# Graph transformer layer: edge counts scattered into two DRAM tables with a chain of waits each, then added by one DMA

## The chip, the cores and the metric

The kernel runs on one core of a Trainium2 chip. The metric is the device time of one execution in microseconds, lower is better. Before the change the median of three runs is 3432.76 us.

## The reference, cut to what matters

The layer takes 1250 nodes of 768 features and 20,000 edges (`src`, `dst`, with `dst` sorted). It normalizes the nodes, runs three graph attention layers and a linear-attention mixer on them, adds both to the input, and runs a feed-forward block with dense attention on the sum. Only the graph attention layers use the edges:

```python
loops = jnp.arange(N, dtype=edge_index.dtype)
src = jnp.concatenate([edge_index[0], loops])
dst = jnp.concatenate([edge_index[1], loops])
x1 = jax.nn.relu(x @ W_ah + b_ah)
xs = [jax.nn.relu(gat_conv(x1, src, dst, W, a_s, a_d, b)) for ...]
...
e = jax.nn.leaky_relu(as_n[src] + ad_n[dst], NEG_SLOPE)      # in gat_conv
m = jax.ops.segment_max(e, dst, num_segments=N)
p = jnp.exp(e - m[dst])
s = jax.ops.segment_sum(p, dst, num_segments=N)
```

The kernel doesn't walk the edges in these layers. It turns the list into a dense table of 1250 x 1250 float32 counts (cell = source * 1250 + destination, 6.25 MB in DRAM), and the attention layers multiply by the counts.

## The kernel before, in words

The program is a row of stages, `front`, `mix`, `lift`, `graph`, `join`, `route`, `attend`, `tail`. Each stage is one block, and all engines meet at the end of a block: no engine starts the next stage before the slowest one has finished this one. 1250 nodes are 10 tiles of 125 partitions.

**`front` (L127 to L341)** normalizes the nodes, transposes them and makes the mixer's values. SyncE (SP) loads the nodes, the edges and the weights, waits for a tile of zeros that GpSimd (POOL) fills at L192, and writes it over the count table with five DMAs of 1220.7 KB (L181) and one short one (L182). It waits at L184 until the table is clear. The edges stand as 125 partitions x 160 columns. For each column TensorE and VectorE compare the 125 cell numbers with each other, so that an edge which repeats a cell within its column sends its count to the first one (`g.edge_add`, the count to add) and goes itself to a spare cell behind the table (`g.edge_cell`, where to add it). After that no cell is named twice within one column.

**`mix` (L358 to L724)** is the mixer. TensorE, ScalarE and VectorE go through six pairs of heads and then through ten tiles of the output product (L556, L570). SP loads the weights `wk` and `wq` of the next pair (L427, L429), and stores the ten result tiles (L432), the last when VectorE has copied it (L723). Beside this, on POOL alone, `scatter_counts` (L344) adds the counts to the table: 160 indirect DMAs, one for each column of edges (L351), each of 125 elements of 4 bytes. Two columns can name the same cell, and the DMA reads, adds and writes. So each DMA waits until the one before has landed:

```python
if b > 0:
    e.wait_ge(g.scattered, 16 * b)
```

After the last one POOL waits for it to land (L354), and only then reaches the end of the block. POOL has nothing else in `mix` but four short memsets.

**`lift` (L728)** is the next block. SP first issues the loads of this stage's weights (L781 to L791), TensorE starts its product at L844 when the first weights are there, and the table is read from L799 on, one tile of 610.4 KB at a time. `graph` (L1000) reads it once more at L1053. Both use `g.table`.

SP, ScalarE and POOL issue DMAs, each on its own queue (q1, q10 and q0 in the profile); an accumulating or indirect DMA goes through POOL's.

Of the kernel before, what the change touches and what calls it, by code (L numbers as in the profile page):

```python
# [26 lines left out]
ALU = mybir.AluOpType  # L27
# [3 lines left out]
N, D = 1250, 768  # L31
T, NT = 125, 10
# [17 lines left out]
CELLS = N * N  # L50
# [41 lines left out]
def weight_view(w):  # L92
    return w.rearrange("(k p) n -> p k n", p=128)
# [7 lines left out]
def node_view(x):  # L101
    return x.rearrange("(t p) d -> p t d", p=T)
# [24 lines left out]
def front(nc, g):  # L127

    with ExitStack() as ctx:
# [12 lines left out]
        zeros = sb("fr_zeros", [T, 2 * N])  # L142
# [28 lines left out]
        with nc.Block() as block:  # L171
            @block.sync
            def _(sp):
                sp.dma_start(x[:], node_view(g.x)).then_inc(x_in, 16)
                sp.dma_start(srci[:], g.src.rearrange("(p b) -> p b", p=T)).then_inc(e_in, 16)
                sp.dma_start(dsti[:], g.dst.rearrange("(p b) -> p b", p=T)).then_inc(e_in, 16)
                sp.dma_start(wv[:], weight_view(g.mix_Wv)).then_inc(wv_in, 16)
                sp.wait_ge(zeroed, 1)
                cells = g.table[0:CELLS].rearrange("(q p r) o -> q p (r o)", p=T, r=2 * N)
                for q in range(NT // 2):  # L180
                    sp.dma_start(cells[q], zeros[:]).then_inc(g.table_sem, 16)  # L181
                sp.dma_start(g.table[CELLS:CELLS + T], zeros[:, 0:1]).then_inc(g.table_sem, 16)  # L182

                sp.wait_ge(g.table_sem, g.TABLE_ZERO)  # L184

# [157 lines left out]

def scatter_counts(e, g, blocks):  # L344


    for b in blocks:

        if b > 0:
            e.wait_ge(g.scattered, 16 * b)  # L350
        e.indirect_dma_start(out=g.table, out_offset=bass.IndirectOffsetOnAxis(  # L351
            ap=g.edge_cell[:, b:b + 1].bitcast(U32), axis=0), in_=g.edge_add[:, b:b + 1], in_offset=None,
            compute_op=ALU.add, bounds_check=CELLS + T - 1).then_inc(g.scattered, 16)
    e.wait_ge(g.scattered, 16 * (blocks[-1] + 1))  # L354

def mix(nc, g, blocks):  # L358
# [4 lines left out]
    with ExitStack() as ctx:  # L363
# [51 lines left out]
        with nc.Block() as block:  # L415
# [20 lines left out]
            @block.gpsimd  # L436
            def _(e):
                e.memset(ones2[:], 1.0).then_inc(pset, 1)
                e.memset(halves[:], 0.0).then_inc(pset, 1)
                e.wait_ge(pset, 2)  # L440
                e.memset(halves[0:DH, 0:DH], 0.5).then_inc(pset, 1)
                e.memset(halves[DH:128, DH:128], 0.5).then_inc(pset, 1)
                e.wait_ge(pset, 4)
                scatter_counts(e, g, blocks)
# [1884 lines left out]
def graph_transformer_layer(  # L2329
    nc: bass.Bass,  # L2330
    x: bass.AP,
    src: bass.AP,
    dst: bass.AP,
    gnn_W_ah: bass.AP,
    gnn_b_ah: bass.AP,
    gnn_W0: bass.AP,
    gnn_a_src0: bass.AP,
    gnn_a_dst0: bass.AP,
    gnn_b0: bass.AP,
    gnn_W1: bass.AP,  # L2340
    gnn_a_src1: bass.AP,
    gnn_a_dst1: bass.AP,
    gnn_b1: bass.AP,
    gnn_W2: bass.AP,
    gnn_a_src2: bass.AP,
    gnn_a_dst2: bass.AP,
    gnn_b2: bass.AP,
    gnn_W_out: bass.AP,
    gnn_b_out: bass.AP,
    mix_Wq: bass.AP,  # L2350
    mix_Wk: bass.AP,
    mix_Wv: bass.AP,
    mix_Wo: bass.AP,
    mix_proj: bass.AP,
    ffn_q_w: bass.AP,
    ffn_q_b: bass.AP,
    ffn_k_w: bass.AP,
    ffn_k_b: bass.AP,
    ffn_ao_w: bass.AP,
    ffn_ao_b: bass.AP,  # L2360
    ffn_recipe: bass.AP,
    ffn_ctx_pat: bass.AP,
    ffn_basis_emb: bass.AP,
    ffn_basis_A: bass.AP,
    ffn_vout_w: bass.AP,
    ffn_vout_b: bass.AP,
    ffn_up_w: bass.AP,
    ffn_up_b: bass.AP,
    ffn_down_w: bass.AP,
    ffn_down_b: bass.AP,  # L2370
    ffn_n1_g: bass.AP,
    ffn_n1_b: bass.AP,
    ffn_n2_g: bass.AP,
    ffn_n2_b: bass.AP,
    out: bass.AP,
):
    g = Env()
    g.x = x
    g.src = src
    g.dst = dst  # L2380
    g.gnn_W_ah = gnn_W_ah
    g.gnn_b_ah = gnn_b_ah
    g.gnn_W0 = gnn_W0
    g.gnn_a_src0 = gnn_a_src0
    g.gnn_a_dst0 = gnn_a_dst0
    g.gnn_b0 = gnn_b0
    g.gnn_W1 = gnn_W1
    g.gnn_a_src1 = gnn_a_src1
    g.gnn_a_dst1 = gnn_a_dst1
    g.gnn_b1 = gnn_b1  # L2390
    g.gnn_W2 = gnn_W2
    g.gnn_a_src2 = gnn_a_src2
    g.gnn_a_dst2 = gnn_a_dst2
    g.gnn_b2 = gnn_b2
    g.gnn_W_out = gnn_W_out
    g.gnn_b_out = gnn_b_out
    g.mix_Wq = mix_Wq
    g.mix_Wk = mix_Wk
    g.mix_Wv = mix_Wv
    g.mix_Wo = mix_Wo  # L2400
    g.mix_proj = mix_proj
    g.ffn_q_w = ffn_q_w
    g.ffn_q_b = ffn_q_b
    g.ffn_k_w = ffn_k_w
    g.ffn_k_b = ffn_k_b
    g.ffn_ao_w = ffn_ao_w
    g.ffn_ao_b = ffn_ao_b
    g.ffn_recipe = ffn_recipe
    g.ffn_ctx_pat = ffn_ctx_pat
    g.ffn_basis_emb = ffn_basis_emb  # L2410
    g.ffn_basis_A = ffn_basis_A
    g.ffn_vout_w = ffn_vout_w
    g.ffn_vout_b = ffn_vout_b
    g.ffn_up_w = ffn_up_w
    g.ffn_up_b = ffn_up_b
    g.ffn_down_w = ffn_down_w
    g.ffn_down_b = ffn_down_b
    g.ffn_n1_g = ffn_n1_g
    g.ffn_n1_b = ffn_n1_b
    g.ffn_n2_g = ffn_n2_g  # L2420
    g.ffn_n2_b = ffn_n2_b
    g.out = out
    g.TABLE_ZERO = 16 * (NT // 2 + 1)
    scratch = lambda n, s: nc.dram_tensor(n, s, F32, kind="Internal").ap()
    g.table = scratch("edge_table", (CELLS + T, 1))
    g.mix_out = scratch("mixer_out", (N, D))
    g.rows, g.uv = scratch("score_rows", (2 * GI, N)), scratch("score_uv", (2 * GI, N))
    g.h = scratch("gnn_h", (GI, N, GC))
    g.node = scratch("gnn_nodes", (N, GL * D))
    g.xj, g.y_dram, g.v_dram = (scratch(n, (N, D)) for n in ("residual", "normed_residual", "values"))  # L2430
    g.sem = lambda n: nc.alloc_semaphore(name=n)
    keep = lambda scope, n, s, d=F32: scope.enter_context(nc.sbuf_tensor(n, s, d))
    with ExitStack() as whole:
        g.ident = keep(whole, "ident", [128, 128])

        with nc.cleanup_on_exit(), ExitStack() as gnn:
            g.table_sem, g.scattered = g.sem("table_zeroed"), g.sem("scattered")
            g.asad, g.as02 = keep(gnn, "asad", [T, NT, 2 * GI]), keep(gnn, "as02", [T, NT, GI])
            with ExitStack() as first:
                g.edge_add, g.edge_cell = keep(first, "edge_add", [T, EB]), keep(first, "edge_cell", [T, EB], I32)  # L2440
                with ExitStack() as values:
                    g.xnT = keep(values, "xnT", [128, KT, N])
                    g.v = keep(values, "mix_v", [T, NT, MH * (DH + 1)])
                    front(nc, g)
                    mix(nc, g, range(EB))
                lift(nc, g)
            graph(nc, g)
        with nc.cleanup_on_exit(), ExitStack() as ffn:

            g.y = g.ao = keep(ffn, "y", [T, NT, D])  # L2450
            g.stats = keep(ffn, "stats", [T, NT, 12])
            join(nc, g)
            with ExitStack() as attention:

                g.nTh, g.nTl = keep(attention, "normed_high", [128, KT, N], F32R), keep(attention, "normed_low", [128, KT, N], F32R)
                route(nc, g)
                attend(nc, g)
            tail(nc, g)
# [22 lines left out]
```

## Time and profile before

| what | value |
|---|---|
| runs | 3430.97, 3432.76, 3434.86 us, median 3432.76 |
| span of the profiled execution, first to last instruction | 3424.7 us |
| granted TensorE clock, mean over the span | 0.883 |
| busy: TensorE, VectorE, ScalarE, GpSimd | 76%, 56%, 33%, 25% |
| `mix`, from SP's first DMA to the next stage's first | 177.6 to 945.9 us |

The profile describes one execution, on the time line of its span. No device time of that execution is given apart from its span; the median of the runs is 8.1 us above the span, which is what lies ahead of the first and behind the last instruction, together with the difference between executions. A change that takes time out of the span takes as much from the median.

How to read it: an engine's busy share is an average over eight stages, and says little here. What counts is which engine arrives last at the end of each block.

### The profile page before, as it was taken

The page shows a single profiled execution, that of the slowest core. Times are in us where ns is not written, and L with a number is a line of the kernel's source. Part 1 is how long each engine was busy: PE and PEld are TensorE (multiplying, and loading weights), DVE is VectorE, ACT ScalarE, POOL GpSimd, SP SyncE. Part 2 cuts the span into 40 slices and gives each one's busy share as a digit, 9 for nine tenths or more (in the row PEclk, how much of TensorE's full clock was granted, in tenths as well). Part 3 has the DMA queues.
Part 4 walks back from the last instruction along what each step waited for, and adds up shares of the span by engine and source line. Part 5 has one row for each costly group of instructions (what it writes and reads, how often), then busy time and mean ns, then how long its engine had stood idle before and what let it go on. Part 6 is the DMA issues. An engine that isn't in the chain of part 4 may idle for free. (4 is left out here: it accounts for less than half of the span.)

```text
span 3424.7 us, 39817 instructions
## 1 busy us (share of the span) xinstructions
PE 2594.2 (76%) x14187; PEld 2234.6 (65%) x14187; DVE 1923.5 (56%) x3031; ACT 1116.7 (33%) x2133; POOL 843.7 (25%) x450
## 2 busy tenths in 40 slices
PE   2988888860086973688888479699969988899576
PEld 1757766760045973688888379644458988888576
DVE  4834444510075996588888432434357887778242
ACT  1124443400001110466666211111135765567121
POOL 2334444434401641033333300010021022210001
PEclk9999999985597986899999799899989999999798
DMA  3021111120042322322222233320010000000302
GB/s 138 10 49 10 10 14 5 7 41 1 1 153 84 115 73 76 122 72 73 72 72 91 71 115 106 119 79 14 18 39 2 17 17 17 17 0 1 118 20 62
DMA packets 177664, 181.26 MB, mean 53 GB/s; under 512 B 80215, under 2 KB 142797, under 8 KB 176942
## 3 DMA queue, kind: packets, MB, share of 16 engines
q1 hardware_dynamic: 83969, 141.04, 12.4%
q0 software_dynamic: 77664, 25.19, 4.5%
q10 hardware_dynamic: 15934, 13.88, 1.3%
q8 instruction: 44, 0.72, 0.1%
q14 instruction: 53, 0.43, 0.0%
HBM read 130.79 MB, written 48.81 MB: 52 GB/s over the span
## 5 line engine op out<-in xcount | busy, mean ns | idle before, releaser
L1195 PE MATMUL gr_acc<-gr_h,gr_ring 125*125 125x193 f32 x2400 | 436.4, 346 | 142.8 <-DVE gr_ring L1158 136.4
L1195 PEld LDWEIGHTS gr_acc<-gr_h,gr_ring 125*125 125x125 f32 x2400 | 424.7, 201 | 154.6 <-DVE gr_ring L1158 104.7
L351 POOL DMA_INDIRECT edge_table<-edge_add,edge_cell x160 | 324.1, 2025 | 440.3 <-DMA edge_table<-edge_add,edge_cell 407.3
L1130 DVE SCALAR_TENSOR_TENSOR gr_ring<-gr_vb,as,gr_ring 125x1250 f32<-125x1250 f32 x120 | 225.7, 1882 | 66.9 <-ACT gr_ring L1096 66.9
L1969 ACT ACTIVATE at_A<-at_S,at_nmax 125x416 f32<-125x416 f32 x360 | 213.8, 611 | 66.6 <-DVE at_nmax L2008 66.6
L2015 DVE TENSOR_TENSOR at_pl<-at_S,at_ph 125x375 fp32r<-125x375 f32 x360 | 190.2, 582 | 62.0 <-ACT at_ph L1962 61.9
L984 DVE CUSTOM_DVE_ANT_0 li_junk<-li_cnt,li_maskT 125x1250 f32<-125x1250 f32 x120 | 219.6, 1830 | 9.0 <-DMA li_cnt<-score_rows 5.2
L1693 PE MATMUL ro_PR<-ro_basis,ro_stage 128*125 128x512 f32 x480 | 213.5, 596 | 0.0
L1158 DVE SCALAR_TENSOR_TENSOR gr_ring<-gr_ring,gr_cnt 125x1250 f32<-125x1250 f32 x120 | 210.8, 1757 | 0.0
L844 PE MATMUL li_A<-xnT,li_wa 128*128 128x512 f32 (+1 forms) x108 | 40.3, 532 | 212.9 <-DMA li_wa<-in_L_gnn_W_ah_dram 212.9
L1096 ACT ACTIVATE gr_ring<-gr_ub,asad 125x1250 f32<-125x1250 f32 x120 | 160.7, 1340 | 108.9 <-PE gr_acc L1195 78.8
L2008 DVE TENSOR_REDUCE at_nmax<-at_S 125x1 f32<-125x1254 f32 x120 | 175.5, 1464 | 33.3 <-PE at_S L1868 23.7
L1114 ACT ACTIVATE gr_ring<-gr_ring 125x1250 f32<-125x1250 f32 x120 | 149.1, 1243 | 131.7 <-DVE gr_ring L1130 131.7
L1962 ACT ACTIVATE at_ph<-at_S 125x375 fp32r<-125x375 f32 x360 | 163.2, 520 | 66.3 <-PE at_S L1905 65.9
L1076 POOL TENSOR_TENSOR gr_node<-gr_node,gr_bias 125x1920 f32<-125x1920 f32 x12 | 78.2, 6514 | 406.6 <-DVE gr_node L1143 406.6
L844 PEld LDWEIGHTS li_A<-xnT,li_wa 128*128 128x128 f32 x108 | 21.1, 197 | 231.7 <-DMA li_wa<-in_L_gnn_W_ah_dram 213.2
L1867 PE MATMUL at_S<-at_kh,at_qq 128*125 128x418 f32 x360 | 149.6, 416 | 15.7 <-DVE at_kl L2002 8.4
L952 DVE TENSOR_TENSOR li_prod<-li_w,li_arow 128x2304 f32<-128x2304 f32 x12 | 30.7, 2558 | 227.5 <-DMA li_arow<-in_L_gnn_a_src_dram 227.1
L1905 PE MATMUL at_S<-ident,at_A 125*125 125x125 f32 x1200 | 154.7, 274 | 4.7 <-ACT at_A L1969 4.7
L1905 PEld LDWEIGHTS at_S<-ident,at_A 125*125 125x125 f32 x1200 | 150.7, 189 | 10.2 <-ACT at_A L1969 8.9
L1693 PEld LDWEIGHTS ro_PR<-ro_basis,ro_stage 128*125 128x125 f32 x480 | 87.9, 190 | 101.1 <-issue 101.1
L1868 PE MATMUL at_S<-at_kl,at_qq 128*125 128x418 f32 x360 | 131.9, 366 | 0.0
(383 smaller groups left out, 6058.3 us busy)
## 6 DMA issues: line engine op xcount, KB each, us to landing
gnn_h<-li_ho ACTq DMA_DIRECT2D x30, 375.0 KB
gr_h<-gnn_h SPq DMA_DIRECT2D x12, 937.5 KB
gnn_nodes<-gr_node POOLq DMA_DIRECT2D x12, 937.5 KB, 13.5
jo_node<-gnn_nodes SPq DMA_DIRECT2D x30, 375.0 KB
li_cnt<-score_rows SPq DMA_DIRECT2D x12, 610.4 KB
gr_ub<-score_uv SPq DMA_DIRECT2D x12, 610.4 KB
gr_vb<-score_uv SPq DMA_DIRECT2D x12, 610.4 KB
li_w<-in_L_gnn_W_dram SPq DMA_DIRECT2D x3, 2304.0 KB, 11.7
```

The source lines that it names most:

```text
L351: e.indirect_dma_start(out=g.table, out_offset=bass.IndirectOffsetOnAxis(ap=g.edge_cell[:, b:b + 1].bitcast(U32), axis=0), in_=g.edge_add[ ...
L984: seq.step(e.tensor_tensor_reduce(junk[:], srow[:, i % 2], maskT[:, d], 1.0, NEG, ALU.add, ALU.max, top[:, i % 2, d:d + 1]))
L1096: e.activation(ring[:, j % RING], ub[:, p], ACT.Identity, bias=g.asad[:, s, bass.ds(i * 2 + p, 1)]).then_inc(a_ok, 1)
L1130: e.scalar_tensor_tensor(out=ring[:, j % RING], in0=vb[:, j // NT], scalar=g.as02[:, j % NT, bass.ds(i * 2 + j // NT, 1)], in1=ring[:, j % ...
L1158: e.scalar_tensor_tensor(out=ring[:, j % RING], in0=ring[:, j % RING], scalar=1.0, in1=cnt[:, j % NT], op0=ALU.min, op1=ALU.mult).then_inc ...
L1195: ins = e.matmul(acc[0:T, d // 2, d % 2 * 256:d % 2 * 256 + HC], ring[:, j % RING, tile(d)], h[:, p, s], start=(s == 0 and d % 2 == 0), st ...
L1693: ins = e.matmul(PR[0:T, c].rearrange("p (n r) -> p n r", r=RANK), stage[:, p, k], basis[:, c * NPB:(c + 1) * NPB, k * RANK:(k + 1) * RANK ...
L1905: ins = e.transpose(S[0:T, u % 2, b, c * T:(c + 1) * T], A[:, u % 2, t * T:(t + 1) * T], g.ident[0:T, 0:T])
L1962: e.activation(*turned(ph, u, b), ACT.Copy).then_inc(at_a, 1)
L1969: e.activation(A[:, s % 2, b * CS:b * CS + n], S[0:T, s % 2, b, 0:n], ACT.Exp, bias=nmax[:, s % 2:s % 2 + 1], accum_out=part[:, s % SLOTS, ...
L2008: e.tensor_reduce(nmax[:, s % 2:s % 2 + 1], S[0:T, s % 2, :, 0:CW], AX.XY, ALU.max, negate=True).then_inc(max_ok, 1)
L2015: e.tensor_tensor(out, transposed, turned(ph, u, b)[0].bitcast(F32), ALU.subtract).then_inc(at_v, 1)
```

## The change

A second table of the same size is cleared as well. Columns of even number are scattered into the first table, of odd number into the second, and each scatter waits for the one two before it, which went to the same table. When both chains have landed, one accumulating DMA on POOL's queue adds the second table to the first, in rows of 1250 elements, and POOL waits for it. The readers of the table are unchanged.

```diff
--- before.py
+++ after.py
@@ -176,10 +176,11 @@
                 sp.dma_start(dsti[:], g.dst.rearrange("(p b) -> p b", p=T)).then_inc(e_in, 16)
                 sp.dma_start(wv[:], weight_view(g.mix_Wv)).then_inc(wv_in, 16)
                 sp.wait_ge(zeroed, 1)
-                cells = g.table[0:CELLS].rearrange("(q p r) o -> q p (r o)", p=T, r=2 * N)
-                for q in range(NT // 2):
-                    sp.dma_start(cells[q], zeros[:]).then_inc(g.table_sem, 16)
-                sp.dma_start(g.table[CELLS:CELLS + T], zeros[:, 0:1]).then_inc(g.table_sem, 16)
+                for table in (g.table, g.table_odd):
+                    cells = table[0:CELLS].rearrange("(q p r) o -> q p (r o)", p=T, r=2 * N)
+                    for q in range(NT // 2):
+                        sp.dma_start(cells[q], zeros[:]).then_inc(g.table_sem, 16)
+                    sp.dma_start(table[CELLS:CELLS + T], zeros[:, 0:1]).then_inc(g.table_sem, 16)
 
                 sp.wait_ge(g.table_sem, g.TABLE_ZERO)
 
@@ -343,15 +344,19 @@
 
 def scatter_counts(e, g, blocks):
 
-
+    tables, landed = (g.table, g.table_odd), (g.scattered_even, g.scattered_odd)
     for b in blocks:
 
-        if b > 0:
-            e.wait_ge(g.scattered, 16 * b)
-        e.indirect_dma_start(out=g.table, out_offset=bass.IndirectOffsetOnAxis(
+        if b > 1:
+            e.wait_ge(landed[b % 2], 16 * (b // 2))
+        e.indirect_dma_start(out=tables[b % 2], out_offset=bass.IndirectOffsetOnAxis(
             ap=g.edge_cell[:, b:b + 1].bitcast(U32), axis=0), in_=g.edge_add[:, b:b + 1], in_offset=None,
-            compute_op=ALU.add, bounds_check=CELLS + T - 1).then_inc(g.scattered, 16)
-    e.wait_ge(g.scattered, 16 * (blocks[-1] + 1))
+            compute_op=ALU.add, bounds_check=CELLS + T - 1).then_inc(landed[b % 2], 16)
+    for s in landed:
+        e.wait_ge(s, 16 * (len(blocks) // 2))
+    rows = lambda t: t[0:CELLS].rearrange("(r c) o -> r (c o)", c=N)
+    e.dma_start(rows(g.table), rows(g.table_odd), accum_op=ALU.add, max_dma_last_dim=4 * N).then_inc(g.merged, 16)
+    e.wait_ge(g.merged, 16)
 
 
 
@@ -2420,9 +2425,9 @@
     g.ffn_n2_g = ffn_n2_g
     g.ffn_n2_b = ffn_n2_b
     g.out = out
-    g.TABLE_ZERO = 16 * (NT // 2 + 1)
+    g.TABLE_ZERO = 2 * 16 * (NT // 2 + 1)
     scratch = lambda n, s: nc.dram_tensor(n, s, F32, kind="Internal").ap()
-    g.table = scratch("edge_table", (CELLS + T, 1))
+    g.table, g.table_odd = scratch("edge_table", (CELLS + T, 1)), scratch("edge_table_odd", (CELLS + T, 1))
     g.mix_out = scratch("mixer_out", (N, D))
     g.rows, g.uv = scratch("score_rows", (2 * GI, N)), scratch("score_uv", (2 * GI, N))
     g.h = scratch("gnn_h", (GI, N, GC))
@@ -2434,7 +2439,8 @@
         g.ident = keep(whole, "ident", [128, 128])
 
         with nc.cleanup_on_exit(), ExitStack() as gnn:
-            g.table_sem, g.scattered = g.sem("table_zeroed"), g.sem("scattered")
+            g.table_sem, g.merged = g.sem("table_zeroed"), g.sem("tables_merged")
+            g.scattered_even, g.scattered_odd = g.sem("scattered_even"), g.sem("scattered_odd")
             g.asad, g.as02 = keep(gnn, "asad", [T, NT, 2 * GI]), keep(gnn, "as02", [T, NT, GI])
             with ExitStack() as first:
                 g.edge_add, g.edge_cell = keep(first, "edge_add", [T, EB]), keep(first, "edge_cell", [T, EB], I32)
```

## Rows read from the trace of the kernel before

**Rows 1.** The page, busy tenths in 40 slices of 85.6 us.

```profile
PE   2988888860086973688888479699969988899576
POOL 2334444434401641033333300010021022210001
```

**Rows 2.** Busy time by engine: start:end, length, PE, PEld, DVE, ACT, POOL, clock, DMA share, GB/s.

```profile
738.00:950.00 212.00, 0.00 (x0) 0.00 (x0) 0.51 (x1) 0.00 (x0) 89.36 (x45) 0.51 0.11 5
```

**Rows 3.** Waits of SP's queue, 640 to 960 us: total, times, longest.

```profile
SPq L415 <- PEq L415: 201.6, 1, 201.6
...
SPq L434 <- DMA mixer_out<-mx_res: 5.2, 1, 5.2
```

**Rows 4.** Instructions by line: the scatter L351, whole span.

```profile
L351 POOL DMA_INDIRECT edge_table<-edge_add,edge_cell x160: 1977/1986/3099, 179.4 to 940.7; - x160
...
  DMA edge_table<-edge_add,edge_cell: 407.3, 148
...
DMA to landing us min/median/max: 3.5/3.6/11.8
```

**Rows 5.** Timeline of POOL in `mix`: start, duration, idle before.

```profile
179.43 2.24 POOL L351 DMA_INDIRECT edge_table<-edge_add,edge_cell  x1 [1.06 <-issue]
192.20 2.04 POOL L351 DMA_INDIRECT edge_table<-edge_add,edge_cell  x1 [10.53 <-DMA edge_table<-edge_add,edge_cell]
...
482.67 1.98 POOL L351 DMA_INDIRECT edge_table<-edge_add,edge_cell  x1 [2.58 <-DMA edge_table<-edge_add,edge_cell]
487.07 1.99 POOL L351 DMA_INDIRECT edge_table<-edge_add,edge_cell  x1 [2.42 <-DMA edge_table<-edge_add,edge_cell]
...
940.73 1.99 POOL L351 DMA_INDIRECT edge_table<-edge_add,edge_cell  x1 [2.42 <-DMA edge_table<-edge_add,edge_cell]
```

**Rows 6.** Timeline of all engines at the mixer's end.

```profile
737.56 0.96 DVE L723 COPY mx_res<-mx_TT 125x768 f32<-125x768 f32 x1 [5.38 <-PE mx_TT L570]
738.54 0.26 SPq L432 DMA_DIRECT2D mixer_out<-mx_res  x1
```

**Rows 7.** Timeline of POOL in `join`: two direct DMAs one behind the other.

```profile
2012.22 0.54 POOL L1276 DMA_DIRECT2D residual<-y  x1 [60.08 <-DVE y L1368]
2012.86 0.53 POOL L1268 DMA_DIRECT2D jo_xt<-in_x_dram  x1
```

**Rows 8.** DMA queues, 800 to 900 us: packets, MB, share of 16 engines; issues.

```profile
q0 software_dynamic: 9152, 0.06, 9.4%
...
edge_table<-edge_add,edge_cell POOLq DMA_INDIRECT x23, 3.6
```

**Rows 9.** DMA queues, 60 to 80 us: the table is cleared.

```profile
q1 hardware_dynamic: 273, 2.63, 31.6%
```

**Rows 10.** Waits of SP's queue, 60 to 180 us.

```profile
SPq L171 <- PEq L171: 79.6, 1, 79.6
SPq L171 <- DMA edge_table<-fr_zeros: 31.9, 1, 31.9
```

**Rows 11.** Instructions writing `gnn_nodes`: a POOL store in 1250 rows of 768 bytes.

```profile
L1083 POOL DMA_DIRECT2D gnn_nodes<-gr_node x12: 1983/1988/2032, 1469.2 to 1933.8; - x12
...
DMA to landing us min/median/max: 13.1/13.5/15.0
```

**Rows 12.** Timeline of SP in `mix` from 540 us.

```profile
540.67 0.37 SPq L429 DMA_DIRECT2D mx_wq<-in_L_mix_Wq_dram  x1
676.56 21.14 SPq L432 DMA_DIRECT2D mixer_out<-mx_res  x4
```

**Rows 13.** VectorE in `mix` by line: duration ns min/median/max, first and last start.

```profile
L690 DVE TENSOR_SCALAR mx_qf<-mx_qf x60: 416/420/898, 249.0 to 654.5; 125x512 f32<-125x512 f32 x60
```

**Rows 14.** VectorE in `mix`, 183 to 744 us: busy us, mean ns.

```profile
L690 DVE TENSOR_SCALAR mx_qf<-mx_qf 125x512 f32<-125x512 f32 x60 | 28.3, 471 | 0.1
```

**Rows 15.** TensorE at the start of `lift`: columns as in rows 2.

```profile
954.00:956.00 2.00, 2.00 (x6) 1.01 (x5) 0.00 (x0) 0.00 (x0) 0.00 (x0) 0.92 1.02 389
```

## The prediction

> **What bounds the kernel now.** I began with the page's 40 slices [rows 1]. TensorE is busy nearly everywhere, but in two slices, from 770 to 941 us, it does nothing, and there POOL alone works. The question is what those slices wait for. The busy times of that stretch [rows 2] say it in numbers: from 738 to 950 us TensorE and ScalarE are at zero, and POOL runs the last 45 of its 160 scatters. The waits of SP's queue [rows 3] give the price: at the end of `mix` SP stands for 201.6 us at the meeting of the engines. The row names the queue that SP meets, not the late engine; by rows 2 the late one can only be POOL. What the mixer itself still needs ends before this wait: VectorE's last copy starts at 737.56, the last store is issued at 738.54 [rows 6] and waited for until 5.2 us later [rows 3], so the mixer is done at 743.9. **The bound of this stage is the chain of scatters, and 201.6 us is all that can be won from it**, because at 743.9 the mixer is next.
>
> Then I read one link of the chain. The 160 scatters start from 179.4 to 940.7 us [rows 4]. POOL works 1.99 us at each, a scatter lands 3.6 us after its issue, and the next starts 4.4 to 4.6 us after the one before [rows 4, 5]. So 1.6 us of a link are data in flight, and some 0.85 us pass from the landing to the next start. POOL idles for 407.3 us behind landings [rows 4]. From the second scatter (192.20) to the last (940.73) there are 158 steps in 748.5 us, 4.74 us each.
>
> **The scatters.** With two tables a scatter waits for the one two before it. Two chains run side by side, each with the old link of 4.74 us, if POOL can start a scatter while another one is in flight. No row of before shows two indirect DMAs in flight, so I bound the step from both sides. Low: half a link, 2.37 us, which is above POOL's own 1.99. High, if chains do overlap: 1.99 plus the 0.85 that lie between landing and start, should POOL's queue do that part only when POOL is free: 2.84. The nearest rows are two direct DMAs that POOL issues one behind the other: they start 0.64 us apart, each being 0.54 long [rows 7], though the first is still to land. There the start-up hides behind the work before. I take 2.37. The first scatter takes 12.8 us to the second in its chain, beside the big weight loads, and I leave that as it is. Last start: 192.2 + 158 x 2.37 = 566.7; landed 3.6 us later: 570. At the high bound it is 645.
>
> **The merge.** One DMA on POOL's queue, 1250 rows of 5000 bytes from DRAM to DRAM with an add, behind both chains. POOL's own work: the store of 1250 rows of 768 bytes holds it 1.99 us [rows 11], and with the start-up of 0.85 I take 3 us. The transfer: 6.25 MB are read twice and written once. The scatters bear this out: in a stretch with 23 of them the queue moves 9152 packets [rows 8], 398 each, three for each of 125 elements and 23 more. What does it run at? While the table is cleared, in rows of 10,000 bytes, 2.63 MB go in 20 us, 132 GB/s at 31.6% of the engines [rows 9], so 5 of 16 at 26 GB/s each. Low bound: all 16 at 26 GB/s, two reads with the write beside them: 12.5 MB at 416 GB/s, 30 us. High bound: the POOL store, which moves 0.96 MB in the 11.5 us between POOL's work and its landing [rows 11], 83 GB/s in short rows, for all three passes, 18.75 MB: 225 us. Nearest in row length and in side (DRAM) is the clearing: 12.5 MB at 132 GB/s, 95 us. I take 95. The merge has landed at 570 + 3 + 95 = 668 us.
>
> The Trainium skill ("DMA: Bandwidth & Descriptors", section "Why a DMA increments its semaphore by 16 and not by 1") says that the number of engines of a DMA is the largest number up to 16 that divides the slowest dimension. Rows 9 agree: 125 partitions went at 31.6%, five engines. By that rule 1250 rows would go on ten engines, an estimate of 48 us in place of 95, and the total would be the same. The skill's "Collectives: The Full Stack" ("The bandwidth ceiling") says that an add in the DMA halves its rate because it reads two sources. No run here shows that yet.
>
> **What covers both.** The mixer runs to 743.9, so the merge has 76 us to spare; even with 2.84 us a step it would land at 743. If that cover were gone, each microsecond of merge would count in full. Its 95 us meet few other loads: the last weight load of the mixer is issued at 540.67 and the first store of results at 676.56 [rows 12].
>
> **The second clearing.** Six more DMAs on SP's queue, behind all loads of `front`, so nothing there is queued behind them. One table takes 6.25 MB at 132 GB/s, 47 us. SP's wait for the zeros lasted 31.9 us, and then SP stood 79.6 us for the others at the end of `front` [rows 10]. 79.6 against 47 leaves 32 us: cost nothing. Without that cover it would be 47 us.
>
> **POOL's doubled rate beside VectorE.** A VectorE operation that takes 420 ns takes up to 898 [rows 13], and 471 in the mean [rows 14]: 60 x 51 ns = 3.1 us in all, with POOL busy 1.99 of every 4.5 us. At nearly twice that share until 570 us, and idle afterwards, the extra is under twice that. I count 1 us on the mixer's end. The Trainium skill ("SBUF — State Buffer", "Who interferes with whom") speaks against the change here: VectorE in its two-port modes and GpSimd lock each other out for a whole operation. The rows bear out an effect, but of 51 ns in the mean; what it would be at worst is a rival below.
>
> **After `mix`.** The loads of `lift` and its cold start move forward unchanged: TensorE is at half clock until about 955 us, and at 0.92 in 954 to 956 [rows 15], and with some 12 us of idle instead of 212 I expect it to start cold as well. Nothing comes back later.
>
> **Sum.** -201.6 (SP's wait) + 1 (VectorE) + 0 (clearing, merge, waits) = -200.6 us. The profiled span is 3424.7; the median of the runs is 8.1 above it. 3432.8 - 200.6 = **3232 us**, 5.8% less. This measurement can tell about 0.2%, 7 us, from no change.
>
> **The rivals.**
>
> *A. The merge outlives the mixer.* It does if it takes over 743.9 - 573 = 171 us, or if both it and the scatters are at their slow ends. At 225 us and 2.37 a step the stage ends at 798, 54 us late: 3286. With 2.84 a step 129 us late: 3361. For it: 5-engine or short-row rates are in the trace, and no DRAM-to-DRAM add is. Against: the rows are long. Chance 0.13.
>
> *B. POOL slows VectorE.* If each of the 60 operations of L690 took the worst 898 ns in place of 471, 60 x 427 ns = 26 us: 3257. Against: the mean is far from that worst. Chance 0.05.
>
> *C. Slower: the merge crowds on one engine.* 12.5 MB at 26 GB/s are 480 us. It would land at 573 + 480 = 1053, against 945.5 (743.9 + 201.6) now: 107 us slower, 3540. The point from which it decides is a merge of 372 us, 34 GB/s of reads. For it: the merge is one DMA on a queue that never showed over 83 GB/s. Against: that queue's stores were spread. Chance 0.04.
>
> *D. The chains don't overlap.* If POOL's queue handled one indirect DMA at a time, whatever the waits, the scatters would end at 944 as now and the merge would stand behind them in the open: +98 + 1, so 3531. For it: the trace shows no two at once. Against: rows 7, and the 1.6 us of flight in which POOL does nothing. Chance 0.06.
>
> **How the numbers follow.** The forecast has 0.72: 3232, alone from 3226 to 3240 (the restart, VectorE and 8 us if the slow step meets a merge of 100). To hold 8 in 10 the range takes in B and the half of A in which only the merge is slow: 3226 to 3290. Left out are the double case of A, C and D. Faster by over 0.2%: the forecast, A and B, 0.90. Slower: C and D, 0.09, with a little of A's far end. Within 0.2%: 0.01.
>
> **What would show it.** Scatters starting 2.3 to 2.5 us apart, the last near 567 us; at 2.84 my bound was the right one, at 4.7 D. The merge landed before 744, and POOL, not SP, standing at the end of `mix`. SP's wait there gone to a few us and the first load of `lift` near 745. SP's wait at the end of `front` near 32 us, and `mix` still starting at 178. L690's mean below 600 ns. The forecast is wrong if SP still waits at the end of `mix` for more than 10 us, or if `lift` to `tail` get longer.

## The result and the profile after

The changed kernel takes 3226.7 us in the median of four runs (3224.2 to 3228.7), the kernel before beside it 3433.4. The ratio is 0.940, interval 0.939 to 0.941. It was forecast at 3232, in a range of 3226 to 3290. A second comparison gave 0.938 (0.936 to 0.940), with 3224.3 and 3437.1 us.

In the profile, the two slices in which TensorE did nothing are gone. These are the busy tenths of TensorE and GpSimd on the page of the changed kernel, in slices of 80.7 us, for [rows 1]:

```profile
PE   2978888898696737888883897899698899889576
POOL 2368888100054401333223000001112202210001
```

POOL is now nearly full from 178 to 578 us and then free, and TensorE goes from the mixer (slices 2 to 8) into `lift` with hardly a gap. The waits of SP's queue from 640 to 960 us answer to [rows 3] (SP's numbers are up by five lines or so, since the diff adds lines):

```profile
SPq L439 <- DMA mixer_out<-mx_res: 5.2, 1, 5.2
SPq L420 <- PEq L420: 0.2, 1, 0.2
```

The 201.6 us at the end of `mix` have become 0.2. SP is now the last to arrive, because it waits for the mixer's last store to land. Its timeline shows when it starts the next stage:

```profile
739.34 0.26 SPq L437 DMA_DIRECT2D mixer_out<-mx_res  x1
745.24 0.41 SPq L786 DMA_DIRECT2D li_bah<-in_L_gnn_b_ah_dram  x1
```

`mix` began at 177.5 and ends at 745.2, 567.7 us in place of 768.2: 200.5 us less, and 200.6 was the forecast. A second profile of the changed kernel has 570.1, which makes 198.1 us less, so the agreement to 0.1 us is luck. TensorE is at half clock again at the start of `lift`, as expected; the window from 745 to 751 us has a granted clock of 0.50.

The chain itself, by line, for [rows 4], and its timeline for [rows 5], with the first, two steady and the last scatters and the merge:

```profile
L352 POOL DMA_INDIRECT edge_table<-edge_add,edge_cell x80: 1977/1983/3150, 179.3 to 574.5; - x80
L352 POOL DMA_INDIRECT edge_table_odd<-edge_add,edge_cell x80: 1973/1976/3135, 181.9 to 576.8; - x80
...
  issue: 51.4, 152
  DMA edge_table_odd<-edge_add,edge_cell: 11.8, 3
  DMA edge_table<-edge_add,edge_cell: 6.2, 5
```

```profile
179.34 2.24 POOL L352 DMA_INDIRECT edge_table<-edge_add,edge_cell  x1 [1.06 <-issue]
181.88 2.03 POOL L352 DMA_INDIRECT edge_table_odd<-edge_add,edge_cell  x1 [0.30 <-issue]
191.97 1.98 POOL L352 DMA_INDIRECT edge_table<-edge_add,edge_cell  x1 [8.06 <-DMA edge_table_odd<-edge_add,edge_cell]
...
241.55 1.98 POOL L352 DMA_INDIRECT edge_table<-edge_add,edge_cell  x1 [0.30 <-issue]
243.84 1.98 POOL L352 DMA_INDIRECT edge_table_odd<-edge_add,edge_cell  x1 [0.31 <-issue]
...
576.79 1.97 POOL L352 DMA_INDIRECT edge_table_odd<-edge_add,edge_cell  x1 [0.30 <-issue]
581.00 1.60 POOL L358 DMA_DIRECT2D edge_table<-edge_table_odd  x1 [2.24 <-DMA edge_table_odd<-edge_add,edge_cell]
```

What to see: before, 148 of 160 scatters were held by a landing; now it is 8 of 160, and before the other 152 stands "issue" (POOL waits for nothing that the profile shows), 0.30 us each in the steady stretches. The steady step is 1.98 + 0.30, or 2.29 us by the starts, and that is POOL's own pace, not half of the old link. A scatter landed 3.6 us after its issue [rows 4]; two steps are 4.58 us, so the landing that a scatter needs is normally past when its turn comes. Over the 157 steps from the third scatter to the last the mean is (576.79 - 191.97) / 157 = 2.45 us, with the scatters of 2.2 to 3.2 us and the few real waits in it.

The merge, from the view of its line and the view of the DMA queues between 581 and 622 us:

```profile
DMA to landing us min/median/max: 34.7/34.7/34.7
```

```profile
DMA  0087999999999999999999999999999820000000
...
q0 software_dynamic: 1280, 6.25, 77.9%
```

It has landed at 616 us, 128 us before 743.9, the mixer's end before the change. The DMA digits stand at nine tenths: nearly all 16 engines work on it. SP's waits in `front`, for [rows 10]:

```profile
SPq L171 <- DMA edge_table_odd<-fr_zeros: 35.4, 1, 35.4
SPq L171 <- PEq L171: 23.6, 1, 23.6
```

SP stood idle for the others at the end of `front` for 79.6 us before, and stands so for 23.6 now: the second clearing took 56 us, and `mix` still starts at 177.5.

### The profile page after: what moved, and what is told of

Read it like the earlier page. It is cut to its first block and busy times, and to the rows that moved or that the text cites. A ratio compares the mean times of both kernels' runs of the same rounds, so it can differ in the third digit from the quotient of the medians.

```text
span 3227.2 us, 39825 instructions
## 1 busy us (share of the span) xinstructions
PE 2595.2 (80%) x14187; PEld 2235.9 (69%) x14187; DVE 1924.3 (60%) x3031; ACT 1117.4 (35%) x2133; POOL 851.9 (26%) x451
## 5 line engine op out<-in xcount | busy, mean ns | idle before, releaser
L352 POOL DMA_INDIRECT edge_table<-edge_add,edge_cell x80 | 166.7, 2084 | 42.2 <-issue 24.2
L352 POOL DMA_INDIRECT edge_table_odd<-edge_add,edge_cell x80 | 164.3, 2053 | 27.3 <-issue 27.3
L1353 DVE TENSOR_TENSOR jo_sl<-jo_TR,jo_sh 128x750 fp32r<-128x750 f32 x30 | 27.8, 939 | 179.4 <-ACT jo_sh L1334 179.4
L1318 PE MATMUL jo_O<-jo_wh,jo_sh 128*125 128x384 f32 x360 | 125.2, 348 | 5.7 <-DVE jo_sl L1353 5.7
```

The source lines that it names most:

```text
L352: e.indirect_dma_start(out=tables[b % 2], out_offset=bass.IndirectOffsetOnAxis(ap=g.edge_cell[:, b:b + 1].bitcast(U32), axis=0), in_=g.edg ...
```

## The experiments

All are changes to the changed kernel, told as a ratio to the kernel before on the same chip. The changed kernel stands at 0.940 and 0.938 in this measure. Stage lengths are taken from SP's timeline, from the first load of `mix` to the first load of `lift`.

**One chain over two tables.**

```diff
-        if b > 1:
-            e.wait_ge(landed[b % 2], 16 * (b // 2))
+        if b > 0:
+            e.wait_ge(landed[(b - 1) % 2], 16 * ((b + 1) // 2))
```

> The changed kernel with both tables, both clearings and the merge, but each scatter waits for the one before it, whichever table that one went to. Theory (the gain is the overlap of two chains, and the merge is free only because the mixer covers it): the step is 4.7 us again, the last scatter lands near 944 us, and the merge stands behind it in the open with 2.2 us of start and 34.7 us to landing, so about 3433 + 37 = 3470 us, 1.1% slower than before. Rival (spreading the counts over two tables makes each scatter itself cheaper, whatever the waits): a step clearly under 4.7 us and a time under 3433.

Measured: 3463.9 us against 3428.3, ratio 1.011 (1.009 to 1.013). `mix` lasts 803.0 us, 34.8 more than before the change. The timeline of POOL at its end and SP's wait there:

```profile
933.22 1.98 POOL L352 DMA_INDIRECT edge_table<-edge_add,edge_cell  x1 [2.57 <-DMA edge_table_odd<-edge_add,edge_cell]
937.67 1.97 POOL L352 DMA_INDIRECT edge_table_odd<-edge_add,edge_cell  x1 [2.48 <-DMA edge_table<-edge_add,edge_cell]
941.83 1.60 POOL L358 DMA_DIRECT2D edge_table<-edge_table_odd  x1 [2.18 <-DMA edge_table_odd<-edge_add,edge_cell]
```

```profile
SPq L420 <- PEq L420: 235.0, 1, 235.0
```

The step is 4.45 us again although the tables alternate. So a second table by itself gives nothing: the gain comes with the sparser waits. The same run shows what the change costs where its chains don't overlap: the merge, 35.0 us to landing, stands in the open.

**No merge** (the odd columns' counts are left out; the two lines of the merge are deleted).

> The changed kernel without the merge: the counts of the odd columns are left out. Theory (the merge lands near 612 us, the mixer ends near 744 us, so the merge is covered): the same time as the changed kernel, ratio to before 0.940, within 0.2%. Rival (the merge's traffic, or POOL's late end, costs something in or behind the mixer): up to 35 us faster than the changed kernel, ratio 0.930 to 0.938.

Measured: 3223.8 us, ratio 0.9405 (0.939 to 0.942); `mix` lasts 570.2 us. Nothing is gained by leaving the merge out: it is covered, within the 2.4 us by which two profiles of the changed kernel differ.

**The merge four times and six times.**

```diff
-    e.dma_start(rows(g.table), rows(g.table_odd), accum_op=ALU.add, max_dma_last_dim=4 * N).then_inc(g.merged, 16)
-    e.wait_ge(g.merged, 16)
+    for i in range(4):
+        e.dma_start(rows(g.table), rows(g.table_odd), accum_op=ALU.add, max_dma_last_dim=4 * N).then_inc(g.merged, 16)
+        e.wait_ge(g.merged, 16 * (i + 1))
```

> The changed kernel with the merge done four times, one behind the other, so the odd counts are added four times over. One merge takes 36.9 us with its start. Theory (the mixer sets the end of the stage, with 132 us to spare behind one merge): the last merge lands near 579 + 148 = 727 us, before 744, and the time stays at that of the changed kernel, ratio 0.940; at most 2 to 3 us more where a merge runs beside the mixer's stores. Rival (the merge already sets the end, or its traffic slows the mixer): 111 us more, ratio 0.972, or a part of that.

Measured: 3231.7 us, ratio 0.943 (0.942 to 0.945). That is 7.9 us more than without the merge, against the same runs of the kernel before; `mix` lasts 575.7 us, 5.6 to 8 more than in the two profiles of the changed kernel. VectorE's timeline near the mixer's end:

```profile
691.24 0.96 DVE L729 COPY mx_res<-mx_TT 125x768 f32<-125x768 f32 x1 [4.56 <-PE mx_TT L576]
702.67 0.96 DVE L729 COPY mx_res<-mx_DD 125x768 f32<-125x768 f32 x1 [9.02 <-DMA mixer_out<-mx_res]
715.70 0.96 DVE L729 COPY mx_res<-mx_TT 125x768 f32<-125x768 f32 x1 [11.22 <-DMA mixer_out<-mx_res]
725.89 0.96 DVE L729 COPY mx_res<-mx_DD 125x768 f32<-125x768 f32 x1 [8.39 <-DMA mixer_out<-mx_res]
```

```profile
680.34 1.45 POOL L359 DMA_DIRECT2D edge_table<-edge_table_odd  x1 [34.42 <-DMA edge_table<-edge_table_odd]
```

My expectation was off by a few microseconds, and the rows say why. The fourth merge, issued at 680.34, runs beside the mixer's stores. A copy normally waits for TensorE; here three copies (and a fourth for 1.1 us) wait for the store of two tiles earlier, which still reads the buffer that they write, so TensorE is held up in turn (19.5 us busy from 700 to 725 us, where it was busy all 25 in the changed kernel). The merge itself stretches from some 35 to 44.9 us. The three merges ahead of it cost nothing: SP issues the first store 498.9 us after the start of `mix` here, and 499.8 in the changed kernel. The cover is thus not one stretch up to 744: a merge is free up to the first store, at about 677, and costs something beside the stores.

> The changed kernel with the merge done six times, one behind the other. Theory: the last merge lands near 579 + 6 x 36.9 = 800 us, 56 us behind the mixer's end, so 56 us more than the changed kernel: about 3283 us, ratio 0.956. Together with the four-fold merge this places the point from which a merge counts at about 165 us of merging. Rival (merges cost in proportion): 5 x 37 = 185 us more, ratio 0.994.

Measured: 3286.7 us, ratio 0.959 (0.958 to 0.961). `mix` lasts 629.7 us, 62 more than in the changed kernel. SP's waits show both parts:

```profile
SPq L421 <- PEq L421: 22.7, 1, 22.7
SPq L440 <- DMA mixer_out<-mx_res: 14.6, 1, 14.6
```

SP waits for POOL again, and the last store takes 14.6 us to be seen in place of 5.2. I had counted 56 us, all of them behind the mixer's end; POOL's chain is longer by merges of up to 46.2 us beside the stores. The time is also made up otherwise than I had it. VectorE's timeline has the mixer's last copy, first in the changed kernel and then here:

```profile
738.35 0.96 DVE L728 COPY mx_res<-mx_TT 125x768 f32<-125x768 f32 x1 [5.38 <-PE mx_TT L575]
765.37 0.96 DVE L729 COPY mx_res<-mx_TT 125x768 f32<-125x768 f32 x1 [10.35 <-DMA mixer_out<-mx_res]
```

After the start of `mix` that is 560.8 and 590.9 us. So of the 62 us some 30 are the mixer held up by its own stores, 9 the slower last store, and 23 SP's wait for POOL.

**Three tables and three chains** (three clearings, two merges; each scatter waits for the third before it). The wait is changed so:

```diff
-        if b > 1:
-            e.wait_ge(landed[b % 2], 16 * (b // 2))
+        if b > 2:
+            e.wait_ge(landed[b % 3], 16 * (b // 3))
```

> Three tables, three chains, each scatter waits for the one three before it, three clearings and two merges. Theory (a step of 2.29 us is POOL's own 1.98 us and 0.30 us to start the next, no longer the landing; the clearing of one more table takes 56 us of SP's queue with 24 us to spare in the first stage): the step stays at 2.29 us, the first stage ends about 32 us later, near 210 us, and the kernel is 32 us slower than the changed one, ratio about 0.949. Rival (the landing still sets the step, two chains at 4.6 us each): a step near 2.0 us, scatters done some 45 us sooner, which nobody would wait for.

Measured: 3263.9 us, ratio 0.950 (0.948 to 0.952), where the changed kernel had 0.938 in the same comparison. By SP's timeline `mix` starts at 210.6, 33 us later than in the changed kernel's profile, and lasts 569.2. By the medians the kernel is 39.7 us slower than the changed one, where I expected 32; by the spans of the two profiles of this comparison it is 36.0. What held POOL before its scatters, and POOL's timeline:

```profile
  issue: 48.3, 156
  DMA edge_table_odd<-edge_add,edge_cell: 6.9, 1
```

```profile
300.99 1.98 POOL L352 DMA_INDIRECT edge_table_odd<-edge_add,edge_cell  x1 [0.30 <-issue]
303.28 1.98 POOL L352 DMA_INDIRECT edge_table_third<-edge_add,edge_cell  x1 [0.30 <-issue]
305.56 2.00 POOL L352 DMA_INDIRECT edge_table<-edge_add,edge_cell  x1 [0.30 <-issue]
```

The step stays at 2.29 us: with two chains POOL is already the bound of the scatters. The clearing was hidden only up to its cover: SP's wait for the others at the end of `front` is 0.2 us here, and what the third clearing needs beyond the 24 us that were left comes out in the open.

**No scatter at all** (all counts are left out, no merge).

> The changed kernel with no scatter and no merge at all: the counts of all edges are left out, the tables stay zero. This is the floor of the stage. Theory (scatters cost the mixer only the lengthening of a few VectorE operations, 489 ns against 420 in the mean for 60 of them, 4 us, and a little for the casts): the stage ends 2 to 6 us sooner than in the changed kernel, ratio 0.938 to 0.940. Rival (POOL's descriptor work and the small packets slow the mixer as a whole): more than 15 us faster, ratio under 0.936.

Measured: 3226.9 us, ratio 0.939 (0.937 to 0.941); `mix` lasts 568.2 us, against 567.7 and 570.1 in two profiles of the changed kernel. VectorE's operation [rows 14], first without scatters, then in the changed kernel:

```profile
L694 DVE TENSOR_SCALAR mx_qf<-mx_qf 125x512 f32<-125x512 f32 x60 | 25.2, 420 | 0.1
```

```profile
L695 DVE TENSOR_SCALAR mx_qf<-mx_qf 125x512 f32<-125x512 f32 x60 | 29.3, 489 | 0.1
```

The scatters do lengthen it, by 4.1 us in all, but the length of the stage doesn't show it. **So the changed kernel stands on the floor of this stage, within the few microseconds that these runs can tell: no better scatter can gain more than that.** The rival's 15 us are out. Of the theory's 2 to 6 us nothing shows (the median is 2.6 us above that of the changed kernel beside it), but its low end is below what these runs can tell.

**The merge in another shape, and as a copy.**

```diff
-    rows = lambda t: t[0:CELLS].rearrange("(r c) o -> r (c o)", c=N)
+    rows = lambda t: t[0:CELLS].rearrange("(p r c) o -> p r (c o)", p=T, c=N)
```

> The merge seen as 125 x 10 rows of 1250 elements in place of 1250 rows, the same bytes and row length. If the number of engines is the largest up to 16 that divides the slowest dimension, 125 gives five engines as in the clearing, and the merge takes about three times as long, near 95 us to landing. If POOL's queue spreads rows over all engines whatever the shape, it lands in 33 to 37 us as before. The time of the kernel stays the same in both cases, since up to 165 us are covered.

Measured in one run: 3220.5 us against 3431.7. Time to landing, from the view of the line:

```profile
DMA to landing us min/median/max: 34.3/34.3/34.3
```

In this form, too, the merge goes over all engines: from 582 to 608 us the DMA share is 1.05, as from 585 to 611 in the changed kernel. Both forms name the same rows in the same order, and the trace doesn't show whether they reach the chip as different shapes.

```diff
-    e.dma_start(rows(g.table), rows(g.table_odd), accum_op=ALU.add, max_dma_last_dim=4 * N).then_inc(g.merged, 16)
+    e.dma_start(rows(g.table), rows(g.table_odd), max_dma_last_dim=4 * N).then_inc(g.merged, 16)
```

> The merge as a plain copy of the second table over the first, on the same queue: the counts of the even columns are lost. If the add halves the rate because two sources are read, the copy lands in 17 to 20 us against 34.7. If the add costs nothing, it lands in 33 to 36 us. The time of the kernel stays the same.

Measured in one run: 3225.4 us. The copy (the even columns' counts are lost) lands sooner:

```profile
DMA to landing us min/median/max: 24.3/24.3/24.3
```

That is neither of the two expectations. A merge with the add took 34.7 and 36.4 us in the two profiles of the changed kernel, so the add costs 10 to 12 us on 24, a factor of 1.4 to 1.5 to landing, not two and not one.

## Why the prediction came out, step by step

**The bound and its price: right.** 201.6 us at the end of `mix` were what the stage could give, and the mixer was next. `mix` got 200.5 us shorter, 198.1 by the second profile. The run with one chain and the run without scatters bracket it: with the chain in the open the stage lasts 803, with no chain at all 568.

**The scatters' step: right in size, wrong in what sets it.** I took half a link, 2.37 us, landing-bound. The average is 2.45, and the last start 576.8, where I had 566.7. (With two chains the scatter at 192 us is the third, so I had one step too many, 2.4 us.) A link holds POOL's own work as well as the flight, and POOL can't do the work of two scatters at once, so half a link was the wrong quantity; that the two numbers lie so close is luck. The steady step is POOL's 1.98 + 0.30, a little above the 2.2 us that half of a steady link of 4.45 would be. My upper bound of 2.84 rested on a start-up of 0.85 that POOL can't hide. 0.30 of it can't be hidden, as the trace shows; the rest is. The three tables settle it: a third chain changes nothing in the steady step, so no landing sets it.

**The merge: mis-sized.** I put 95 us on five engines, from the clearing as the nearest row, and the merge took 34.7 from issue to landing, close to my low bound of 30. The term that failed is the number of engines: a row of SP's queue does not tell how POOL's queue spreads its work. The error didn't reach the sum, since both values lie under the cover. "Three packets for each element" in the scatters did not carry over either: POOL's queue moved 1280 packets for 1250 rows.

The Trainium skill ("DMA: Bandwidth & Descriptors", section "Why a DMA increments its semaphore by 16 and not by 1") let me estimate ten engines and 48 us from its divisor rule. The same section names an exception for some direct copies of GpSimd's queue, which go on all 16. The merge, though it adds, behaved like that exception in both forms, and the rule held for SP's clearing [rows 9]. The Trainium skill's "Collectives: The Full Stack" ("The bandwidth ceiling") puts ReduceScatter at half the rate of AllGather, because its add reads two sources. Here an add takes 34.7 and 36.4 us against 24.3 for the copy; the measurement decides, so a factor of 1.4 to 1.5 for this transfer.

**The cover: larger than needed, but of two kinds.** I named 743.9 as its end and the stores from 676.56 as traffic that it meets. The fourfold merge showed that this meeting costs 5 to 8 us, where I had priced only the end. At the size that I forecast (landing at 668) it would just have missed the stores.

**The second clearing: hidden, as forecast.** 56 us in place of 47: the bulk at the rate of [rows 9], and behind it one more short DMA, whose price I left out. In the view of the DMA queues from 95 to 180 us the bulk runs at some 130 GB/s until about 145 us, and then only 5 to 9 GB/s move until about 152. 24 us were left of the cover where I expected 32.

**VectorE: 1 us forecast, nothing found.** The mean rose from 471 to 489 ns, and it is 420 without scatters; in the length of the stage no effect shows. The direction is that of the Trainium skill's rule ("SBUF — State Buffer", "Who interferes with whom").

**Nothing came back later: right.** From the first load of `lift` to the end of the span were 2478.8 us before and 2482.0 after, and in the second profile of the changed kernel 2478.8. So what follows `mix` differs by up to 3 us from execution to execution.

**The rivals.** *A* and *C* wanted a merge of over 171 and of 372 us, and it took 34.7. *B* wanted 898 ns in the mean, and it was 489. *D* wanted steps of 4.7 us, and the steady step is 2.29.

**The last 6 us: not in the sum, and open.** The medians differ by 206.6 us, where the sum had 200.6. It is not a single case: the second comparison has 212.9 us, and the runs without the merge and without scatters have 204.5 and 210.3. The profiles show nothing of it, as the stage gives 200.5 or 198.1 us and what follows gets no shorter. There is one profile of the kernel before, and its execution was a fast one. The other runs took 1.5 us more than their spans (3437.1 with 3435.6), so I estimate 3426.2 us for it, 7 us under the median beside the changed kernel. Where its slower executions lose those microseconds is not shown. Among the runs of the kernel before, the longest has a lower granted clock than the shortest (0.878 at 3442.3 us, 0.882 at 3425.1). My range went 5 us below what 201.6 us would give, without a term that says why. The measured 3226.7 lies 0.7 us above its low end, 3226, and the 3224.3 of the second comparison lies below it; to that extent it was luck.

## What to carry to other kernels

Look for the engine that the others wait for at the end of a stage, read the wait of one that is ready, and take that wait as the most a change can give; here the stage met it within 1 to 4 us, though two costs beside it were mis-sized. A chain of dependent DMAs is shortened by making the dependence sparser, and a second buffer pays only through the waits that it removes; here two chains were enough to make the issuing engine's own time the bound, and a third bought nothing. Before counting on half a link, take from the link what the issuing engine must do itself. When work is added under a cover, price it also against the transfers that run beside it: the cover for a large DMA ended where the stage's own stores began, 67 us before the stage did.

## What the hardware showed that I had not expected

- Back-to-back indirect DMAs of 125 elements on POOL's queue cost 2.29 us each, 1.98 of work and 0.30 between them, with two chains and with three.
- An accumulating DRAM-to-DRAM DMA of 6.25 MB in 5000-byte rows lands in 34.1 to 36.8 us on nearly all 16 engines, over the runs in which no stores run beside it, where SP's clearing of the same bytes, from 125 partitions, ran at 31.6% of them. The plain copy lands in 24.3 us.
- In the runs with four and six merges, such a DMA and SP's stores slowed each other: a store of 375 KB held its buffer so long that the copy two tiles later mostly waited 7 to 14 us for it, and the merge went from about 35 to 45 us.
